# Turning the split row maxima of an attention with four 128x128 transposes, nine steps ahead

### What does this kernel compute?

```python
x = x + attention(_gn(x))                    # the change is in here
x = x + experts(_gn(x))
x = x + sphere_conv(_gn(x), w2, b2)
x = x + sphere_conv(_gn(x), w3, b3)

# attention, per batch b and channel c: 8 heads of 32 rows, 512 positions
q, k = _rope(conv(Wq x)), _rope(conv(Wk x)); v = conv(Wv x)
qk = einsum('bceqd,bcekd->bceqk', q, k) / sqrt(h)
a = softmax(qk, axis=-1)
o = einsum('bceqk,bcekd->bceqd', a, v)
```

### What does the change do?

The maxima are stored with the query tile outside and the head inside, so that the four heads of a tile, 32 columns each, form one 128x128 block. One transpose then turns a tile, where four matmuls with 32 stationary columns did it before. The scores run 9 steps ahead instead of 11, the maxima are turned in step 7 of a half instead of step 6, and the turnings that came out for a half number below 0 (at step -10, with 11 steps ahead) are left out.

```diff
-    LEAD, RING, KEPT = 11, 3, 4
-    V_AT, M_AT, AV_LAG = 4, 6, 3
+    LEAD, RING, KEPT = 9, 3, 4
+    V_AT, M_AT, AV_LAG = 4, 7, 3
...
-    nm = g_.sb("nm", [P, 2, HPF, WT])
-    nmx = g_.sb("nmx", [P, 2, HPF, WT, DH], F32R)
+    nm = g_.sb("nm", [P, 2, WT, HPF])
+    nmx = g_.sb("nmx", [P, 2, WT, HPF, DH], F32R)
...
-        if n % PER_G == M_AT and n // PER_G + 1 < NG:
+        if n % PER_G == M_AT and 0 <= n // PER_G + 1 < NG:
             turn["maxima", n // PER_G + 1] = len(turn)
...
                 for t in range(WT):
-                    for h in range(HPF):
-                        ins = nc.tensor.matmul(ps_c[h * DH:(h + 1) * DH, e % RING, t * P:(t + 1) * P],
-                                               nmx[:, g % 2, h, t].bitcast(F32), eye[:, :], start=True, stop=True)
+                    ins = nc.tensor.transpose(ps_c[:, e % RING, t * P:(t + 1) * P],
+                                              nmx[:, g % 2, t].bitcast(F32).rearrange("p h d -> p (h d)"), eye[:, :])
                 ins.then_inc(filled, 1)
...
-                nc.vector.tensor_reduce(nm[:, g % 2, h, t:t + 1], ps_a[:, e % RING], AX_X, ALU.max, negate=True).then_inc(maxed, 1)
+                nc.vector.tensor_reduce(nm[:, g % 2, t, h:h + 1], ps_a[:, e % RING], AX_X, ALU.max, negate=True).then_inc(maxed, 1)
...
-                high, low = (nmx[:, g % 2, :, :, k:k + 1].rearrange("p h t o -> p h (t o)") for k in range(2))
+                high, low = (nmx[:, g % 2, :, :, k:k + 1].rearrange("p t h o -> p t (h o)") for k in range(2))
```

More of the change, by code:

```diff
@@ L592, in attention @@
             turn["keys", n, 0], turn["keys", n, 1] = len(turn), len(turn) + 1
-        if n % PER_G == V_AT and n // PER_G + 1 < NG:
+        if n % PER_G == V_AT and 0 <= n // PER_G + 1 < NG:
             turn["values", n // PER_G + 1] = len(turn)
-        if n % PER_G == M_AT and n // PER_G + 1 < NG:
+        if n % PER_G == M_AT and 0 <= n // PER_G + 1 < NG:
             turn["maxima", n // PER_G + 1] = len(turn)
```

### Where does the old version spend its time?

How to read it: one execution, slowest core, us unless ns; L and a number is a source line. 1 busy time by engine, 2 the same in 40 slices (tenths; PEclk the granted TensorE clock), 3 DMA queues, 4 the chain that set the end, 5 groups by cost and what they waited for, 6 DMA issues and landing times. The chain is left out here.

```text
span 2805.7 us, 40298 instructions
## 1 busy us (share of the span) xinstructions
PE 2390.0 (85%) x14872; PEld 1638.0 (58%) x14872; DVE 1521.0 (54%) x2191; ACT 973.5 (35%) x1825; POOL 1045.2 (37%) x804
## 2 busy tenths in 40 slices
PE   2984879998879999745799999999995899958899
PEld 2873734443844444311677777877783667646676
DVE  4442457775456776215354444444546787557764
ACT  1320025555005555100344444544533541045400
POOL 2220056672054674100133322322333556435664
PEclk9996969999969999878899999999997999979999
DMA  6654811010920010459433344244313441044410
GB/s 190 205 196 123 212 39 46 36 47 20 248 82 35 35 46 24 146 164 326 165 135 106 117 139 139 90 139 139 124 45 108 151 149 36 17 118 147 142 38 13
DMA packets 145960, 314.08 MB, mean 112 GB/s; under 512 B 24426, under 2 KB 40554, under 8 KB 137578
## 3 DMA queue, kind: packets, MB, share of 16 engines
q1 hardware_dynamic: 115338, 260.48, 29.3%
q10 hardware_dynamic: 28160, 43.00, 5.0%
q0 software_dynamic: 2304, 8.39, 0.8%
HBM read 218.85 MB, written 76.19 MB: 105 GB/s over the span
## 5 line engine op out<-in xcount | busy, mean ns | idle before, releaser
L815 DVE TENSOR_REDUCE at_nm<-at_ps_a 128x1 f32<-128x512 f32 x512 | 326.4, 679 | 190.0 <-PE at_ps_a L668 190.0
L1230 DVE TENSOR_TENSOR ml_f_low<-ml_f,ml_f_high 128x512 fp32r<-128x512 f32 x128 | 177.0, 1383 | 388.2 <-ACT ml_f_high L1205 388.2
L1279 POOL TENSOR_TENSOR ml_ht_low<-ml_hf,ml_ht_high 128x512 fp32r<-128x512 f32 x128 | 166.0, 1297 | 543.1 <-ACT ml_hf L1202 543.1
L759 ACT ACTIVATE at_pt<-at_ps_c 128x512 f32<-128x512 f32 x512 | 278.0, 595 | 229.2 <-PE at_ps_c L685 229.2
L1403 POOL TENSOR_TENSOR sb_tmp<-sb_coef,sb_wx 128x312 f32<-128x312 f32 x206 | 184.0, 930 | 116.5 <-DMA sb_coef<-tab_sphere 88.3
L1403 POOL TENSOR_TENSOR sa_tmp<-sa_coef,sa_wx 128x312 f32<-128x312 f32 x206 | 184.2, 930 | 115.2 <-DMA sa_coef<-tab_sphere 86.1
L1201 ACT ACTIVATE ml_ht_high<-ml_ps_h,ml_b1t 128x512 fp32r<-128x512 f32 x128 | 88.1, 689 | 375.9 <-PE ml_ps_h L1140 341.9
L1151 PE MATMUL ml_ps_o<-ml_f_high,ml_ht_high 128*128 128x512 f32 x512 | 201.1, 393 | 19.7 <-POOL ml_ht_low L1279 10.7
L1140 PE MATMUL ml_ps_h<-ml_xt_high,ml_f_high 128*128 128x512 f32 x512 | 205.2, 401 | 10.7 <-issue 7.2
L509 PE MATMUL cv_ps_pc<-at_taps,cv_z 128*128 128x96 f32 x1248 | 154.7, 284 | 64.0 <-DMA cv_z<-z_scratch 63.6
L1515 PE MATMUL sb_ps_z<-sb_xn_high,sb_m_high 128*104 128x512 f32 x412 | 166.6, 404 | 41.2 <-DVE sb_m_low L1418 41.2
(11 more groups left out here) (186 smaller groups left out, 5454.9 us busy)
## 6 DMA issues: line engine op xcount, KB each, us to landing
ml_f<-in_L_conv_fc_weight SPq DMA_DIRECT2D x64, 1024.0 KB, 4.8
cv_z<-z_scratch SPq DMA_DIRECT2D x104, 384.0 KB, 7.6
z_scratch<-pj_z SPq DMA_DIRECT2D x64, 384.0 KB, 2.3
at_ts<-at_q SPq DMA_DIRECT2D x64, 256.0 KB, 2.5
sa_xw<-x SPq DMA_DIRECT2D x40, 256.0 KB, 4.3
sb_xw<-x SPq DMA_DIRECT2D x40, 256.0 KB, 4.5
pj_x<-in_x SPq DMA_DIRECT2D x4, 2048.0 KB, 15.8
attended<-at_osb SPq DMA_DIRECT2D x32, 256.0 KB, 2.0
```

The source lines that it names most:

```text
L759: nc.scalar.activation(pt[:, t, h], ps_c[:, e % RING], ACT.Exp).then_inc(emptied, 1)
L815: nc.vector.tensor_reduce(nm[:, g % 2, h, t:t + 1], ps_a[:, e % RING], AX_X, ALU.max, negate=True).then_inc(maxed, 1)
L1230: nc.vector.tensor_tensor(f2p[1][:, s % 2], f2[:, s // CH % 2, s % CH], f2p[0][:, s % 2].bitcast(F32), ALU.subtract).then_inc(f2_low, 1)
L1279: nc.gpsimd.tensor_tensor(hT[1][:, s % 2], hf[:, s % 2], hT[0][:, s % 2].bitcast(F32), ALU.subtract).then_inc(h_low, 1)
```

### How fast was the old version?

| | |
|---|---|
| median of 3 runs | 2808.96 us (2808.49 to 2817.55) |
| profiled execution | 2807.41 us, span 2805.7 us |
| busy over the span | PE 85%, PEld 58%, DVE 54%, ACT 35%, POOL 37% |
| attention, batch 0 | about 351 to 700 us |
| attention, batch 1 | about 791 to 1140 us |
| 400 to 680 us: busy, clock | PE 278.03, DVE 194.15, ACT 160.55, POOL 159.24 us; 0.99 |
| 366 to 389 us: clock | 0.50 |

### What was expected?

TensorE was taken to set the pace (278 of 280 us). A loss of 22 us over 15 halves of 2 batches, less 10 us gained at the two starts, gave 12 us slower: 2821 us, range 2804 to 2831.

### Did it help?

The edit cost 0.84% of the run time.

The changed kernel takes 2833.22 us (median of 5 runs, 2829.27 to 2843.68) against 2810.32 us (5 runs, 2808.49 to 2817.55): a ratio of 1.0084, 95% interval 1.0059 to 1.0109. It is slower by 23 us. The direction was forecast, the size (12 us, at most 2831 us) was not.

The account below looks back on a forecast made before the run.

Parts of the forecast that it names:

- The wait for the copy: Step 8 waits for ScalarE's copy of the turned maxima: step 7 about 3.47 us, 0.73 us lost a half, 22 us over all.
- The forecast's way to a faster kernel: Copy's wait mostly hidden, TensorE waiting for VectorE there anyway: halves cost nothing, starts' gain stays, 2799 us; faster given 0.15.
- The step that failed: Split moved from before the first reciprocal: VectorE forward by 0.4 us, step 7 starting near 596.73, no cost at the new place.
- the split's 0.4 us: Moving the split away from before the first reciprocal was to bring VectorE forward by 0.4 us.
- The starts: Each start saves two steps of scores alone, 2.43 us each, and the 1.01 us empty turning: 5.9 us, 5.0 after deduction.
- The 0.9 us: Taken off each start's 5.9 us gain for two joint steps that now run at the lower clock.
- VectorE's lateness: VectorE, late from two reciprocals, does step 6's maxima only at 596.45; TensorE needs the first, so step 7 starts little earlier.
- the forecast's way to a worse time: A fall of the clock from the new pauses would make it worse than forecast; no size or separate chance given.

### Why the prediction had the direction right and the size wrong

The main cause of the slowdown: split and turning of the maxima were put where two waits fall on TensorE's path, 50.1 us in the attentions of both batches. About half of it is ScalarE's copy of the turned maxima, for which the next step waits (25.3 us less when that wait alone was put off to the matmul that needs the copy). The other half is VectorE's subtraction, held at 2.29 us instead of 0.19 by a GpSimd multiplication (24.6 us less when GpSimd alone was made to start behind it). With both gone the kernel took 2781.73 us, against 2833.22 with the change and 2810.32 before it. With 9 steps ahead the split falls into step 6 of a half instead of step 4, and the turning was put into step 7; these two moves were not tried apart.

- The wait for the copy was forecast, and its size held. The step with the turning was to last 3.47 us; with the subtraction no longer held it lasted 3.56 us. The half was to grow from 18.73 us by 0.73; in that same run it took 19.49 us, which is 0.76 more. The forecast's way to a faster kernel, a copy hidden behind VectorE, did not come: the copy's wait alone was worth 25.3 us.
- The step that failed is the price of the split in its new place, which the forecast put at nothing. It took the split's 0.4 us off VectorE in step 4, and let the turning behind step 7 begin as early as that of the values does, without a wait for the split. In the old place GpSimd was idle. In the new one GpSimd has just ended its division, which the two reciprocals in front release, and starts its next multiplication at 582.49, 0.11 us ahead of VectorE's subtraction at 582.60. The subtraction ends at 584.89, with the multiplication, near 584.85. Twenty-four of the 32 subtractions are long, TensorE waited 23.7 us for them in all, and the half grew by 1.80 us instead of 0.73. The trace of the kernel before showed where GpSimd would be: the multiplication follows the division at once and runs 2.38 us, and the division follows the reciprocals. It did not show that a subtraction is held there, as its own took 0.19 us in all 32 halves. A timeline of GpSimd beside the new place of the split was what the forecast lacked.
- The Trainium skill, "SBUF — State Buffer", section "Who interferes with whom", says that a VectorE instruction with two inputs in SBUF and a GpSimd instruction that reads SBUF exclude each other for the whole instruction, and that the one that is issued first has it. The traces agree: the subtraction, with two SBUF inputs, took 2.29 us where it started 0.11 us behind the multiplication, and 0.19 us where the multiplication was made to wait for it.
- The starts came out near the forecast, which gave each 5.9 us for two steps of scores and an empty turning less. From a batch's first maxima to its first exponential the first batch took 29.4 us before (361.74 to 391.1) and 23.8 after (356.90 to 380.7), 5.6 us less. The 0.9 us that the forecast took off for joint steps at the lower clock was not measured apart. The whole attention keeps less of it: with both waits removed, the schedule with 9 steps ahead is only 3.9 us shorter than the transposes with 11 steps ahead (649.7 and 653.6 us for both batches). A half is 0.15 us longer there (18.68 and 18.53 us), which takes some 4.5 us of the gain; the remainder was not followed up.
- The transposes gain, for which the forecast's sum had no term of its own: it let their gain vanish behind VectorE's lateness. With them and without the empty turnings, but on the old schedule, the kernel took 2786.69 us and the attention 653.6 instead of 666.0 us; with the empty turnings alone left out the attention took 664.4. A half fell by 0.20 us (18.73 to 18.53).
- The attention in sum: 12.5 us gained by the transposes and the dropped empty turnings, 50.1 lost by the two waits, 3.9 gained by 9 steps ahead. That is +33.7 against +33.8 from before to after; these are differences along a row of four traces and add up by their making. The independent sum is that of the two waits, 24.6 and 25.3 us each alone and 50.1 together.
- A fall of the clock, the forecast's way to a worse time, plays no part in the loss: in the attention of the changed kernel the granted clock was 1.00 from 400 to 680 us, against 0.99 before. With the old, longer turning on the new schedule it does: in five halves the step behind the turning then ran at 0.50 and the half took 1.5 us more.
- Outside the attention the changed kernel gained about 12 us, which no step of the forecast held. It did not come from the new schedule: with the two empty turnings left out of the kernel before, and nothing else, the time fell to 0.9936 of it (0.9915 to 0.9958), although the attention became only 1.7 us shorter, and the perceptron layer took 727.6 instead of 737.8 us. All seven kernels without the empty turnings had this layer at 726 to 728 us in their traces; of the kernel with them there is one trace. In that trace TensorE pauses for 3.73 and 3.52 us, waiting for nothing that the profile shows, before the second and the third pass of its loop in this layer, and 18 blocks of instructions are loaded from 1530 to 1920 us; in the seven others no block is loaded in these passes and the pauses are absent. That the loading makes the pauses is argued, and why the shorter program is spared it stays open. Without this gain the change would have cost about 34 us, nearly three times the forecast. That the time came out only 2 us above the forecast's range is luck: a price left out and a gain left out stood against each other.

### What carries over to other kernels?

When a small instruction is moved to another step, lay the timelines of all engines beside its new place, not only that of its own engine. Here a VectorE instruction of 0.19 us with two SBUF inputs landed just behind the start of a GpSimd instruction of 2.36 us and paid for the rest of that, and a single wait that made GpSimd start behind it gave the time back. Turn a tile at least one step before its first user waits for the copy, or put that wait down to the very matmul that reads the copy.

### What did the runs show of the hardware?

- A held VectorE instruction shows as busy, not as idle: the 128x16 subtraction has 2.29 us of duration and no bracket with a releaser. It can be told by its spread over one form (185 ns at the least, 2290 in the median), and by the GpSimd instruction that ends with it.
- The maxima, which read PSUM, are not held. At 584.81 two of them take 1.27 us beside a GpSimd multiplication that starts at 584.80, as they take 1.22 to 1.29 us elsewhere.
- A cast with one SBUF input was long as well: in the first half of each batch of the changed kernel the 128x16 cast started inside a GpSimd addition and took 1.01 and 1.00 us (from 375.41 and 836.62), against a median of 0.21, and it ended with that addition (376.42, near 376.38). That looks like the same hold on an instruction with one input; no run moved GpSimd away from it.
- TensorE's clock fell from 1.00 to 0.50 of full speed (2.4 to 1.2 GHz) in five steps right behind a turning step of 5.07 us; behind the changed kernel's turning steps of 4.60 us it stayed at 1.00.
- A loop far behind a change can be loaded anew in each pass or not at all: 18 instruction blocks in the perceptron layer's second and third pass with the empty turnings in the program, none without them, and a layer of 737.8 or 727.6 us.
- Two edits that each remove a wait of about 25 us in the same step added to within 0.2 us (49.9 and 50.1), because the waits lie one behind the other.
